# A recommendation kernel rewritten: chunks of 128 rows as steps, all tiles unrolled, the numeric block in one tile, the output as a row

### What is the reference?

```python
# x_num (512, 13), x_cat (512, 26); tables of 26 fields x 12500 rows; K = 64
lin = bias + x_num @ w_num + lin_cat[fid, x_cat].sum(axis=1)
vn = x_num[:, :, None] * v_num[None, :, :]
vc = v_cat[fid, x_cat]                              # (512, 26, 64)
v = jnp.concatenate([vn, vc], axis=1)
sum_v = v.sum(axis=1)
interactions = 0.5 * (sum_v * sum_v - (v * v).sum(axis=1)).sum(axis=1, keepdims=True)
deep_in = jnp.concatenate([x_num, vc.reshape(vc.shape[0], -1)], axis=1)
h = relu(deep_in @ W1 + b1)                         # 1677 -> 1024
h = relu(h @ W2 + b2)                               # -> 512
h = relu(h @ W3 + b3)                               # -> 256
return lin + interactions + h @ Wo + bo
```

### What does the change do?

Everything works by chunk (13 a tile) and no longer by group, in two transposition buffers and four slots of `x_hi` and `x_lo`; squares and sums stay by group, with two sets of results for alternate tiles. All four tiles are written out, each engine with its own order, and layer 3 of a tile runs in the next one. A step turns chunk c+1 between the first two products and the last four of chunk c. The index columns of tile 0 are loaded and made first. The numeric inputs, their weights and the biases come as one array of 16 rows, loaded four times into the partitions of one tile; ScalarE copies it whole and VectorE makes the low parts in the second, third and fourth stacks of 32 partitions. The first part of a step (`layer1_a`) is the high by high products, the second (`layer1_b`) the other four. The numeric product is added late in layer 1 instead of starting it. The last layer 2 is done in two column halves with the last layer 3 interleaved, and results are turned into a row on one partition by two small products, stored by two DMAs (tiles 0 to 2, and tile 3) instead of four.

```diff
-            sp.dma_start(cat[:, :, :], x_cat.rearrange("(t p) f -> p t f", p=P)).then_inc(cat_in, 16)
+            sp.dma_start(cat[:, 0, :], x_cat[0:P, :]).then_inc(cat_in[0], 16)
+            weight(0)
+            weight(1)
+            sp.dma_start(cat[:, 1:TILES, :], by_tile[:, 1:TILES, :]).then_inc(cat_in[1], 16)
+            weight(2)
+            sp.wait_ge(num_zeroed, 1)
+            for k in range(P // STACK):
+                sp.dma_start(hidden[k * STACK:k * STACK + NROWS, :], numeric).then_inc(num_in, 16)
+            weight(3)
...
-            with sp.Fori(0, TILES) as t:
-                sp.wait_ge(result_done, t + 1)
-                sp.dma_start(out[bass.ds(t * P, P), :], result[:, bass.ds(t, 1)]).then_inc(stored, 16)
-            sp.wait_ge(stored, 16 * TILES)
+            flat = out.rearrange("b o -> o b")
+            sp.wait_ge(result_done, LAST)
+            sp.dma_start(flat[:, 0:LAST * P], out_row[:, 0:LAST * P]).then_inc(stored, 16)
+            sp.wait_ge(result_done, TILES)
+            sp.dma_start(flat[:, LAST * P:BATCH], out_row[:, LAST * P:BATCH]).then_inc(stored, 16)
+            sp.wait_ge(stored, 32)
...
-                for j in range(GROUPS):
-                    pool.wait_ge(rows_ready, t * GROUPS + j + 1)
+                if t < 2:
+                    pool.wait_ge(rows_ready, t + 1)
+                for c in range(CHUNKS):
                     if t > 0:
-                        pool.wait_ge(xt_done, (t - 1) * GROUPS + j + 1)
-                        pool.wait_ge(squared, (t - 1) * GROUPS + j + 1)
-                        pool.wait_ge(summed, 2 * ((t - 1) * GROUPS + j + 1))
-                    for f in range(*fields_of(j)):
+                        pool.wait_ge(xt_done, (t - 1) * CHUNKS + c + 1)
+                        if c % 2 == 0:
+                            pool.wait_ge(squared, (t - 1) * GROUPS + c // 2 + 1)
+                            pool.wait_ge(summed, 2 * ((t - 1) * GROUPS + c // 2 + 1))
+                    for a in range(2):
                         pool.indirect_dma_start(
-                            g[:, f // 2, (f % 2) * ROW:(f % 2 + 1) * ROW], None, table,
-                            bass.IndirectOffsetOnAxis(row_now[:, f:f + 1], 0)).then_inc(rows_in[j], 16)
+                            g[:, c, a * ROW:(a + 1) * ROW], None, table,
+                            bass.IndirectOffsetOnAxis(rows[:, t, 2 * c + a:2 * c + a + 1], 0))\
+                            .then_inc(rows_in[c], 16)
...
+            def numeric_high():
+                act.wait_ge(num_in, 64)
+                act.activation(num_r[:, :], hidden[:, :], ACT.Copy).then_inc(num_hi_made, 1)
...
+            def row_numbers(cols, step):
+                dve.tensor_scalar(wrap[:, cols], flat[:, cols], 0.0, float(VOCAB), ALU.is_lt, ALU.mult)\
+                   .then_inc(index_step, 1)
+                dve.wait_ge(index_step, step + 1)
+                dve.scalar_tensor_tensor(wrap[:, cols], flat[:, cols], -float(VOCAB), wrap[:, cols],
+                                         ALU.max, ALU.add).then_inc(index_step, 1)
+                dve.wait_ge(index_step, step + 2)
+                dve.wait_ge(base_made, 1)
+                dve.scalar_tensor_tensor(all_rows[:, cols], wrap[:, cols], float(VOCAB - 1), base[:, cols],
+                                         ALU.min, ALU.add).then_inc(rows_ready, 1)
...
+            def numeric_low(parts, cols):
+                tile = num_r[parts, cols]
+                dve.tensor_tensor(tile, hidden[parts, cols], tile.bitcast(F32), ALU.subtract)\
+                   .then_inc(num_lo_made, 1)
...
+            def turn_rows(t, c):
+                n = t * CHUNKS + c
+                if n >= 2:
+                    pe.wait_ge(xlo_done, n - 1)
+                chunk_landed(pe, t, c)
+                pe.transpose(xt(n), g[:, c, 1:1 + P], ident[:, :]).then_inc(xt_done, 1)
+
+            def step(t, c):
+                layer1_a(t, c)
+                turn_rows(t, c + 1)
+                layer1_b(t, c)
...
+            def result_row(t, n):
+                pe.wait_ge(fm_done, t + 1)
+                pe.matmul(xt_rows(n), fm[:, t:t + 1], ident[:, :], start=True, stop=False)
+                pe.wait_ge(deep_done, t + 1)
+                pe.matmul(xt_rows(n), deep[:, t:t + 1], ident[:, :], start=False, stop=True)\
+                    .then_inc(row_turned, 1)
...
-            with pe.Fori(2, TILES) as t:
-                tile(t)
-            layer3(TILES - 2)
-            turn_hidden1(TILES - 1, False)
-            layer2(TILES - 1, 0, False)
-            layer2(TILES - 1, 1, False)
-            last_layer3()
+            for t in range(2, TILES):
...
+                turn_rows(t, 0)
+                turn_hidden1(t - 1)
+                layer2(t - 1, 0)
+                step(t, 0)
+                layer2(t - 1, 1)
+                step(t, 1)
+                step(t, 2)
+                turn_hidden2(t - 1)
+                step(t, 3)
+                layer3(t - 1)
+                step(t, 4)
+                layer1_numeric(t)
...
+                for c in range(8, CHUNKS - 1):
+                    step(t, c)
+                layer1_last(t)
+            turn_hidden1(LAST)
+            parts = [(acc2[:, 0:QUARTER], 0), (xt_ps[0][:, 0:QUARTER], QUARTER)]
...
+            part2_high(range(4, 8), *parts[0])
+            pe.wait_ge(h1lo_done, 2 * LAST + 2)
+            part2_low(range(4, 8), *parts[0]).then_inc(l2_done, 1)
+            part2_high(range(4, 8), *parts[1])
+            pe.wait_ge(relu2, TILES)
+            for c in range(2):
+                mm = pe.transpose(ht_ps[0][:, c * P:(c + 1) * P], h2[:, c * P:(c + 1) * P], ident[:, :])
+            mm.then_inc(h2t_done, 1)
+            part2_low(range(4, 8), *parts[1]).then_inc(l2_done, 1)
...
+            result_row(LAST, 1)
```

More of the change, by code:

```diff
@@ L250, in high_part @@
             def high_part(i):
[L251 to L264, removed]
@@ L267, in _ @@
[L267 to L274, removed]
@@ new lines, in squares @@
+            def squares(t, j):
+                c0, c1 = chunks_of(j)
+                for c in range(c0, c1):
+                    chunk_landed(act, t, c)
+                if j == 0 and t >= 2:
+                    act.wait_ge(fm_done, t - 1)
+                if t * GROUPS + j > 0:
+                    act.wait_ge(squared, t * GROUPS + j)
+                act.activation(junk_sq[:, 0:(c1 - c0) * P], embeddings(j), ACT.Square,
+                               accum_out=sq_sum[:, t % 2, j:j + 1]).then_inc(squared, 1)
@@ L343, in tile @@
-            def tile(t):
-                act.wait_ge(num_added, t)
-                num_now(t)
-                hidden1_relu(t - 1)
-                hidden1_high(t - 1)
-                group(t, 0, False)
-                group(t, 1, False)
-                group(t, 2, False)
+            high_part(0)
+            high_part(1)
+            for c in range(CHUNKS):
+                x_high(0, c)
+                if c + 2 <= W1_ITEMS + 1:
+                    high_part(c + 2)
+                if c % 2 or c == CHUNKS - 1:
+                    squares(0, c // 2)
+                if c == 4:
+                    numeric_high()
+                if c == 7:
+                    numeric_squares()
@@ new lines, in _ @@
+            hidden1_relu(0)
+            x_high(1, 0)
+            high_part(15)
+            x_high(1, 1)
+            squares(1, 0)
+            high_part(16)
+            x_high(1, 2)
+            high_part(17)
+            x_high(1, 3)
+            squares(1, 1)
+            x_high(1, 4)
+            hidden1_high(0, 0)
+            hidden1_high(0, 1)
+            x_high(1, 5)
+            squares(1, 2)
+            x_high(1, 6)
+            hidden2_relu(0)
+            x_high(1, 7)
+            squares(1, 3)
@@ L352, in tile @@
+            hidden2_high(0)
+            for c in range(8, CHUNKS):
+                x_high(1, c)
+                if c % 2 or c == CHUNKS - 1:
+                    squares(1, c // 2)
+            for t in range(2, TILES):
+                hidden1_relu(t - 1)
+                x_high(t, 0)
+                hidden1_high(t - 1, 0)
+                hidden1_high(t - 1, 1)
+                x_high(t, 1)
+                squares(t, 0)
+                x_high(t, 2)
                 hidden2_relu(t - 1)
-                group(t, 3, False)
+                x_high(t, 3)
+                squares(t, 1)
@@ L354, in tile @@
                 hidden2_high(t - 1)
-                for j in range(4, GROUPS):
-                    group(t, j, False)
-            for j in range(GROUPS):
-                for i in items_in_group(j):
-                    high_part(i)
-                group(0, j, True)
-            tile_1()
-            with act.Fori(2, TILES) as t:
-                tile(t)
-            hidden1_relu(TILES - 1)
-            hidden1_high(TILES - 1)
+                for c in range(4, CHUNKS):
+                    x_high(t, c)
+                    if c % 2 or c == CHUNKS - 1:
```

(229 more changed lines are left out.)

510 lines of the change are left out of this document (163 added, 347 removed).

### Where does the old version spend its time?

The page is one execution under the profiler, slowest core; times in us unless marked ns, Lnnn a source line. Parts: engine busy times, 40 slices in busy tenths (PEclk is TensorE's granted clock), DMA queues, the critical chain, the costliest instruction groups (busy, mean ns, idle before and its releaser), DMA issues.

```text
span 168.8 us, 1990 instructions
## 1 busy us (share of the span) xinstructions
PE 130.8 (77%) x584; PEld 101.8 (60%) x584; DVE 77.5 (46%) x205; ACT 57.2 (34%) x140; POOL 104.8 (62%) x112
## 2 busy tenths in 40 slices
PE   0019695794966997979993599999999999999700
PEld 0018474573745775857871487887888888788500
DVE  1594979375568828045650202455532245560200
ACT  3991565552425643223140103422401333130300
POOL 2677787778777777777777777777777772000000
PEclk9999999698799999999998579999999999999985
DMA  5759788979655433433244433323343341000000
GB/s 110 266 149 225 205 263 227 308 153 290 170 123 35 137 26 25 27 25 35 24 26 24 29 28 26 31 30 24 28 25 25 29 27 16 0 2 0 0 0 0
DMA packets 7319, 13.48 MB, mean 80 GB/s; under 512 B 3120, under 2 KB 3280, under 8 KB 7312
## 3 DMA queue, kind: packets, MB, share of 16 engines
q0 software_dynamic: 3328, 3.47, 24.2%
q1 hardware_dynamic: 3792, 9.76, 18.8%
q10 hardware_dynamic: 192, 0.17, 0.3%
HBM read 13.39 MB, written 0.00 MB: 79 GB/s over the span
## 4 chain that ended last, share of the span: by engine, by line
PE 42%; POOL 25%; DMA 15%; issue 8%; DVE 3%; ACT 1%; POOLq 0%; ACTq 0%; DVEq 0%
POOL g L234 25%; DMA g<-in_table,row_now 13%; PE acc L604 8%; PE acc L608 8%; PE acc L605 8%; PE acc L642 4%; PE acc L643 3%; PE acc L646 3%; PE xt_ps L577 3%; DMA cat<-in_x_cat 2%; PE ht_ps L623 1%; DVE field_sum L448 1%; PE acc L667 1%; DVE x_lo L444 1%; ACT x_hi L291 1%
## 5 line engine op out<-in xcount | busy, mean ns | idle before, releaser
L234 POOL DMA_INDIRECT g<-in_table,row_now x104 | 103.9, 999 | 34.6 <-issue 28.9
L604 PE MATMUL acc<-w_hi,x_hi 128*128 128x512 f32 x104 | 45.9, 441 | 0.0
L605 PE MATMUL acc<-w_lo,x_hi 128*128 128x512 f32 x104 | 42.9, 413 | 0.0
L444 DVE TENSOR_TENSOR x_lo<-xt_ps,x_hi 128x256 fp32r<-128x256 f32 (+1 forms) x28 | 11.3, 405 | 59.2 <-ACT x_hi L291 59.2
L291 ACT ACTIVATE x_hi<-xt_ps 128x256 fp32r<-128x256 f32 (+1 forms) x28 | 10.3, 369 | 71.3 <-PE xt_ps L577 71.3
L608 PE MATMUL acc<-w_hi,x_lo 128*128 128x512 f32 x104 | 34.5, 414 | 0.0
L577 PE MATMUL xt_ps<-ident,g 128*128 128x128 f32 x52 | 11.6, 301 | 16.3 <-DMA g<-in_table,row_now 16.3
L608 PEld LDWEIGHTS acc<-w_hi,x_lo 128*128 128x128 f32 x104 | 20.7, 200 | 5.1
L604 PEld LDWEIGHTS acc<-w_hi,x_hi 128*128 128x128 f32 x104 | 21.0, 202 | 4.5 <-issue 0.4
L605 PEld LDWEIGHTS acc<-w_lo,x_hi 128*128 128x128 f32 x104 | 21.0, 202 | 3.7
L417 DVE TENSOR_TENSOR w_lo<-raw,w_hi 128x1024 fp32r<-128x1024 f32 x18 | 21.3, 1222 | 1.6 <-ACT w_hi L252 1.4
(11 more groups left out here) (86 smaller groups left out, 116.5 us busy)
## 6 DMA issues: line engine op xcount, KB each, us to landing
raw<-in_weights SPq DMA_DIRECT2D x18, 512.0 KB, 4.7
g<-in_table,row_now POOLq DMA_INDIRECT x104, 3.6
consts<-in_row_consts ACTq DMA_DIRECT2D x1, 129.0 KB, 3.3
raw<-in_num_weights SPq DMA_DIRECT2D x1, 128.0 KB, 3.1
raw<-in_x_rows SPq DMA_DIRECT2D x1, 128.0 KB, 3.5
out<-result SPq DMA_DIRECT2D x4, 0.5 KB, 7.7
cat<-in_x_cat SPq DMA_DIRECT2D x1, 52.0 KB, 2.8
h<-in_num_vectors ACTq DMA_DIRECT2D x1, 40.2 KB, 2.2
```

The costliest lines, as they stand in the source:

```text
L234: pool.indirect_dma_start(g[:, f // 2, (f % 2) * ROW:(f % 2 + 1) * ROW], None, table, bass.IndirectOffsetOnAxis(row_now[:, f:f + 1], 0)).t ...
L444: dve.tensor_tensor(x_lo[:, x_cols(j), :], xt_ps[j % 2][:, 0:width].rearrange("p (c b) -> p c b", b=P), x_hi[:, x_cols(j), :].bitcast(F32) ...
L604: pe.matmul(acc, x_hi[:, at, :], w_hi[:, c, w], start=False, stop=False)
L605: pe.matmul(acc, x_hi[:, at, :], w_lo[:, c, w], start=False, stop=False)
```

### How long did it take before?

| | |
|---|---|
| median of 3 runs | 169.36 us (168.24 to 170.32) |
| profiled execution | 170.63 us, span 168.8 us |
| mean granted TensorE clock | 0.944 |
| TensorE matmuls busy | 130.8 us (77%) x584 |
| VectorE busy | 77.5 us (46%) x205 |
| ScalarE busy | 57.2 us (34%) x140 |
| GpSimd busy | 104.8 us (62%) x112 |
| chain that ended last | TensorE 42%, GpSimd 25%, DMA 15%, issue 8% |

### Faster or slower?

Faster: a run takes 5.3% less time than it did.

The kernel after takes 162.1 us (median of 10 runs, 159.28 to 164.34), the kernel before in the same runs 170.28 us (168.24 to 171.27). The ratio is 0.947, with a 95% interval of 0.940 to 0.955: 5.3% faster. It counts only each kernel's fast runs, those within 1.5% of its fastest, and so lies a little under the 0.952 of the two medians. The profiled execution took 160.23 us, with a span of 158.4 us and a mean granted clock of 1.0.

What follows compares the result with a forecast made beforehand. The prediction took GpSimd's gathers as the bound, the end being last gather, landing and everything behind it. From 169.4 us it took 0.5, 2.6 and 5.0, giving 161.3; it predicted 161 us, range 157 to 166.

Steps and rivals of the forecast that it cites:

- the start of the gathers: At GpSimd's first gather: a smaller first index load and one index step fewer may start the stream 0.5 us earlier.
- the last layers: From the last turned chunk at 144.61 to the store's issue: 16.1 us falls to about 13.5, 2.6 us less.
- the store: At the output's end: landing falls from 7.7 us for 128 elements to about 2.7 for a 512-byte row, 5 less.
- What sets the end: At the kernel's end: last of GpSimd's 104 gathers, plus its 3.6 us landing, plus everything behind; TensorE's slack goes to gathers.
- a hint that the early gathers might lose less to VectorE: In the early gathers: less lost to VectorE may bring the sum of 161.3 us to 161.
- The prediction's own parts: Behind the last turned chunk: layer 3 of tile 2 moved, 2.0 us; split, 1.7 off; bare relu 0.8, row turn 0.7 on.
- The split of the last layer 2: In the last tile's layer 2: column halves hide relu, transposition and copies, about 1.7 us.
- The relu and the row turn: Behind the last turned chunk: layer 1's relu, now bare, costs 0.8 us; turning the row through TensorE adds 0.7.
- The way to the other side: At the end: store keeps 7.7 us, TensorE waits and does the last layers at 1.2 GHz, 4 us more; 169 us.

### Why was the prediction right?

The forecast was 161 us in a range of 157 to 166; measured were 162.1 us, a ratio of 0.947 [0.940, 0.955]. The main cause of the gain is the output: one row of 512 bytes instead of 128 single elements for each tile. With the row store alone put into the old kernel, its time fell from 168.73 to 163.4 us, ratio 0.968 [0.961, 0.974], and with the old column stores put back into the new kernel the whole gain was gone: 170.95 us, ratio 1.015 [1.007, 1.024]. The rest of the gain, some 2 points, is the new order of work. From the profile of the old kernel with the row store alone to that of the kernel after, the span falls from 161.6 to 158.4 us, and 2.9 us of it lie between the last turned chunk (two table rows per sample) and the store's issue.

The mechanism was right, but that the time came within 1.1 us is partly luck. The forecast fall of 8.1 us was 0.5 for the start of the gathers, 2.6 for the last layers and 5.0 for the store. The two profiles, 10.4 us apart, have -0.4 for the last gather's start, 2.3 for the last layers and 6.6 for the store, and 1.9 for a lag of TensorE that the sum did not have. The medians lie 8.2 us apart.

**What sets the end: right for the kernel after, not quite for the kernel before.** The prediction said that GpSimd's 104 gathers, one each 1.25 us without a wait, set the end, and that TensorE only has slack to give them. When VectorE no longer made the low parts of the weights, the last gather was issued at 133.60 us instead of 139.62, and the span ended at 152.4 instead of 158.4. From the last gather to the end it is 18.8 us in both. For the kernel before, the prediction took the last turned chunk, 4.4 us behind the last gather's end, as that gather's landing of 3.6 us. But the landing counts from the gather's start: this one landed 3.3 us after 139.23, at 142.5, and its chunk was turned at 144.61. TensorE was about 2 us late there, and had not waited for rows since 94.88 us.

**The store: right in kind, too small.** The term was 5.0 us, from the 7.7 us that the column store took to land and a row store guessed at 2.7 us from a load's. In the profiles the end behind the last issue went from 8.1 to 1.5 us, 6.6 us. With only the last tile stored as a column the new kernel took 166.86 us, ratio 0.989 [0.979, 0.999], 4.2 points above its 0.947. The Trainium skill, page "DMA: Bandwidth & Descriptors", section "Specifications", says that transfers below 512 bytes are done as read-modify-write. The elements of 4 bytes lie below that and the row does not, and the direction agrees with the 8.1 and 1.5 us, but no run here tells the size of an element from the number of them.

**The stores in the middle: missed.** The prediction counted the column store only at the end. In the kernel before, a gather issued at 84.31 us, beside tile 0's store at 84.58, took 10.43 us to land instead of the usual 3.6; TensorE idled 4.87 us for it and then ran at 1.2 GHz, products advancing by 0.43 us instead of 0.24. With the stores of tiles 0 to 2 left out that wait was gone, but the time fell by only 0.5 us (ratio 0.997 [0.992, 1.002]), because TensorE had caught up most of the stall by the end. In the new order the same stores would have been dear: all four as columns 1.015, only the last one 0.989. With all four, one gather took 8.05 us to land, TensorE waited 4.10 us for it and was still 4.0 us further behind at the end.

**The start of the gathers: wrong in its effect.** The term was 0.5 us earlier, with a hint that the early gathers might lose less to VectorE. The stream began 1.28 us earlier, but from first to last gather it took 135.98 us instead of 134.31, and its last gather started 0.39 us later. 12 gathers took over 1.2 us instead of 7, each of them begun inside one of VectorE's long subtractions of two tiles in SBUF, the on-chip memory. With the 18 subtractions of the weights (high part from the raw value) cut to 32 columns the stream took 130.1 us. In the old kernel these came mostly in pairs, and the traces show a pair holding one gather only, as the next begins when the pair is over; in the new one all 18 stand apart and each has a gather begin inside it. No run changed the pairing alone. Nor is the number of slow gathers fixed: four profiles whose gathers are issued by the same code had 12, 13, 13 and 15, and the last gather started at 139.62, 140.95, 141.19 and 143.38 us. That fits the spread of the kernel after's times (159.28 to 164.34 us).

**TensorE's lag: missed.** The last gathered chunk was turned 5.4 us after the last gather's start before, 3.5 us after it now. Most of these 1.9 us look like what was left of the stall beside tile 0's store: in both profiles of the old order without column stores in the middle (the row store alone, and the stores of tiles 0 to 2 left out) the lag was 3.97 us. With the last gather's 0.39 us to the bad, the last turned chunk came 1.53 us earlier, where the forecast was 0.5 from the start.

**From the last turned chunk to the store's issue: total nearly right, parts wrong.** Forecast was a fall from 16.1 to about 13.5 us; it fell to 13.84. (The prediction's own parts, 2.0 and 1.7 off, 0.8 and 0.7 on, give 13.9.) Moving tile 2's layer 3 ahead takes out the 2.0 us it had there. The split of the last layer 2 was counted at 1.7 us; undone, the stretch grew from 13.84 to 14.29 us, so it is worth 0.45. The finer step, which had no term, makes up for part: layer 1 ends 2.6 us after the last turned chunk instead of 3.1, with ten products behind the turn and not twelve. The relu and the row turn cost less than was feared: the eight turns that wait for the relu took 1.45 us instead of 1.03, and from the last sum to the store's issue it is 0.78 us instead of 0.38, about 0.4 us each for the forecast 0.8 and 0.7.

**The way to the other side.** It needed the store to keep its 7.7 us and the clock to fall in the late waits. The store took 1.5 us, and the profiled execution was granted the full clock throughout, with waits of 0.7 and 0.9 us before the last chunks.

### What carries over to other kernels?

Turn results into a row before storing them: here a turn and a copy of 0.6 us replaced 6.5 us behind the last issue. Ask also what a scattered store does to the transfers issued beside it, since it costs most where the consumer has no slack left to catch up: 4.87 us of waiting left 1.4 us at the end of one kernel, 4.10 us left 4.0 in another. When an engine that issues gathers never waits for another, look at the few instructions of its stream that are longer than the rest and at what ran on VectorE just then; removing them moved the end one for one.

### What did the runs show of the hardware?

- A gather that starts while VectorE subtracts two SBUF tiles (1.22 us for 128x1024) is held. In the kernel after 18 gathers began inside such a subtraction of the weights and ended 0.81 to 0.91 us after its end; the earlier in it they began, the longer they took, up to 1.69 us instead of 0.94. 13 gathers that began inside a reduction kept 0.94 us, and 9 that began inside a subtraction with one input in PSUM (the matmul's output memory) 0.94 or 0.95. The Trainium skill, page "SBUF — State Buffer", section "Who interferes with whom", says that a VectorE instruction with two SBUF inputs contends with a GpSimd instruction that reads SBUF. These gathers take their row numbers from a tile in SBUF, and the trace agrees, with 1.69 and 1.62 us in the rows shown; that it is this read which waits, no run here shows.
- A store of 128 single elements on SyncE's queue delays gathers in flight or issued beside it. All four such stores that had gathers beside them did so, in two kernels: the slowest gather took 10.4, 7.4, 7.5 and 8.05 us to land instead of a median of 3.6 or less. Without such a store, no gather issued behind 78 us took more than 3.8 us in the kernel after, the old one with the row store, and the old one with only its last store. What the two share on the way is not shown by these runs.
